# Projections of the first pass on four column tiles of 32 pixels, with the scores of each pair issued alone

## What was changed

Each product of 128 stationary pixels becomes four products of 32 pixels, one on each of four column tiles of 32; each moves the same 496 columns and writes its 32 partitions of the same PSUM bank. The scores are issued for one pair in the middle of every pair from the fifth on, for the pair five behind; the last five pairs' scores follow after the loop.

```diff
+BLOCK = 32
+LAG = KVR - 1

             def project(p, t, c):
-                g, out = p // 2, kv_ps[p % KVPS][:, t, :]
-                px = slice((2 * (p % 2) + t) * W, (2 * (p % 2) + t + 1) * W)
-                pe.matmul(out, hi(c, g)[:, px], wkv_hi[:, c, :], start=c == 0, stop=False)
-                pe.matmul(out, hi(c, g)[:, px], wkv_lo[:, c, :], start=False, stop=False)
-                return pe.matmul(out, lo(c, g)[:, px], wkv_hi[:, c, :], start=False, stop=c == CH - 1)
+                g, x0 = p // 2, (2 * (p % 2) + t) * W
+                products = ((hi, wkv_hi), (hi, wkv_lo), (lo, wkv_hi))
+                for i, (part, weights) in enumerate(products):
+                    for b in range(W // BLOCK):
+                        px = slice(x0 + b * BLOCK, x0 + (b + 1) * BLOCK)
+                        out = kv_ps[p % KVPS][b * BLOCK:(b + 1) * BLOCK, t, :]
+                        mm = pe.matmul(out, part(c, g)[:, px], weights[:, c, :], start=c == 0 and i == 0,
+                                       stop=c == CH - 1 and i == 2)
+                return mm

                     for c in range(CH):
                         mm = project(p, t, c)
-                    if t == 0 and p >= KVR and p % 2 == 0:
-                        scores(p - KVR)
-                        scores(p - KVR + 1)
-                    if t == 0 and p == PAIRS - 1:
-                        scores(p - KVR + 1)
-                        scores(p - KVR + 2)
+                    if t == 0 and p >= LAG:
+                        scores(p - LAG)

-            for p in range(PAIRS - 4, PAIRS):
+            for p in range(PAIRS - LAG, PAIRS):
                 scores(p)
```

## What the kernel has to compute

```python
x0 = x
x = group_norm(x)                       # 32 groups
xs = pixels_by_channels(x)              # [n, 256], n = 16384
q = (xs + pos) @ Wq.T + bq              # 8 heads of 32 channels
k = layernorm((xs + pos) @ Wk.T + bk)   # within a head
v = layernorm(xs @ Wv.T + bv)
scores = einsum("hnd,hne->hde", k, v) / n
out = einsum("hnd,hde->hne", q, scores)
y = x0 + layernorm(out + out)           # over the 256 channels
```

## The kernel as it stood

| | before |
|---|---|
| median time | 387.19 us |
| the profiled execution's own time | 388.46 us |
| its span on the slowest core | 386.7 us |
| spans of the 8 cores | 382.6 to 386.7 us |
| PE busy | 331.8 us (86%) x3956 |
| VectorE (DVE) busy | 318.8 us (82%) |
| ScalarE (ACT) busy | 292.4 us (76%) |
| GpSimd (POOL) busy | 239.1 us (62%) |
| mean granted TensorE clock, cores | 0.930 to 0.948 |

### One profiled run, no edit

The page is one execution under the profiler, slowest core; times in us unless marked ns, Lnnn a source line. Parts: engine busy times, 40 slices in busy tenths (PEclk is TensorE's granted clock), DMA queues, the critical chain, the costliest instruction groups (busy, mean ns, idle before and its releaser), DMA issues.

```text
span 386.7 us, 9985 instructions; the slowest of 8 cores (382.6 to 386.7 us)
## 1 busy us (share of the span) xinstructions
PE 331.8 (86%) x3956; PEld 215.1 (56%) x3956; DVE 318.8 (82%) x702; ACT 292.4 (76%) x581; POOL 239.1 (62%) x256
## 2 busy tenths in 40 slices
PE   2702246999999999999999999979999999999982
PEld 2601112444554554554554554537899999999971
DVE  0798999699889889889888888876889888988893
ACT  1034798499998998989899576433899999999992
POOL 1533276269786886877778665530367666676792
PEclk9865586799999999999999999999999999999998
DMA  7999995055656555555555655567499999999435
GB/s 190 310 327 335 323 322 162 4 115 100 93 89 87 95 87 86 93 88 88 93 88 88 92 88 89 103 177 241 148 285 289 314 298 306 304 304 305 153 133 211
DMA packets 40238, 68.67 MB, mean 178 GB/s; under 512 B 2656, under 2 KB 19552, under 8 KB 40192
## 3 DMA queue, kind: packets, MB, share of 16 engines
q1 hardware_dynamic: 40144, 67.92, 67.7%
q0 software_dynamic: 48, 0.13, 0.1%
HBM read 51.13 MB, written 16.90 MB: 176 GB/s over the span
## 4 chain that ended last, share of the span: by engine, by line
PE 50%; ACT 23%; DMA 14%; DVE 6%; issue 4%; SPq 1%; POOL 0%; DVEq 0%
PE ps L1076 14%; DMA x_image<-x_dram 14%; PE ps L1077 14%; PE ps L1078 14%; ACT sq L863 11%; ACT kv L889 10%; PE ps L1106 6%; ACT ostd L860 2%; DVE orstd L630 2%; DVE stats L414 1%; DVE obn L622 1%; SPq L353 1%; PE ps L1061 1%; DVE sq L617 0%; DVE u L502 0%
## 5 line engine op out<-in xcount | busy, mean ns | idle before, releaser
L1076 PE MATMUL ps<-wkv_hi,x_image 128*128 128x496 f16 x256 | 96.7, 378 | 7.0 <-POOL x_image L970 6.3
L1077 PE MATMUL ps<-wkv_lo,x_image 128*128 128x496 f16 x256 | 96.3, 376 | 0.0
L1078 PE MATMUL ps<-wkv_hi,x_image 128*128 128x496 f16 x256 | 96.3, 376 | 0.0
L522 DVE TENSOR_TENSOR kv<-ps,kvtab 128x992 f32<-128x992 f32 x63 | 74.9, 1190 | 24.1 <-PE ps L1078 23.5
L809 ACT ACTIVATE sq<-kv 128x992 f32<-128x992 f32 x63 | 65.1, 1033 | 26.3 <-DVE kv L522 25.1
L546 DVE TENSOR_REDUCE ssum<-sq 128x32 f32<-128x992 f32 x63 | 71.1, 1130 | 0.0
L1125 PE MATMUL ps<-sq,x_image 128*128 128x256 f16 x256 | 69.8, 273 | 0.2 <-DVE sq L601 0.2
L1127 PE MATMUL ps<-sq,x_image 128*128 128x256 f16 x256 | 69.8, 273 | 0.0
L1126 PE MATMUL ps<-sq,x_image 128*128 128x256 f16 x256 | 69.8, 273 | 0.0
L986 POOL TENSOR_TENSOR kv<-kv,factor 128x512 f32<-128x512 f32 x63 | 66.0, 1048 | 4.9
L992 POOL TENSOR_TENSOR x_image<-x_image,kv 128x1024 f32<-128x1024 f32 x23 | 54.2, 2357 | 23.0 <-ACT kv L889 11.3
(11 more groups left out here) (144 smaller groups left out, 467.8 us busy)
## 6 DMA issues: line engine op xcount, KB each, us to landing
x_image<-x_dram SPq DMA_DIRECT2D x57, 512.0 KB, 11.8
kvtab<-vrow_dram SPq DMA_DIRECT2D x64, 248.0 KB, 5.2
y_dram<-x_image SPq DMA_DIRECT2D x23, 512.0 KB, 4.8
kv<-x_dram SPq DMA_DIRECT2D x4, 512.0 KB, 7.9
y_dram<-kv SPq DMA_DIRECT2D x4, 512.0 KB, 5.8
kvtab<-x_dram SPq DMA_DIRECT2D x3, 512.0 KB, 5.9
y_dram<-kvtab SPq DMA_DIRECT2D x3, 512.0 KB, 4.0
y_dram<-x_image SPq DMA_DIRECT2D x4, 256.0 KB, 3.3
```

What stands on the lines that cost most here:

```text
L522: dve.tensor_tensor(kept_places(kv[q][:]), heads(kv_ps[p % KVPS]), heads(kvtab[p % TABR][:, :, 0:KV]), ALU.add).then_inc(kv_evac, 1)
L1076: pe.matmul(out, hi(c, g)[:, px], wkv_hi[:, c, :], start=c == 0, stop=False)
L1077: pe.matmul(out, hi(c, g)[:, px], wkv_lo[:, c, :], start=False, stop=False)
L1078: return pe.matmul(out, lo(c, g)[:, px], wkv_hi[:, c, :], start=False, stop=c == CH - 1)
```

## On the chip

Slower: a run takes 0.98% more time than it did.

| | before | after |
|---|---|---|
| median time | 387.19 us (386.87 to 388.07, 5 runs) | 392.94 us (389.31 to 410.49, 5 runs) |
| ratio | | 1.0098, 95% interval 1.0073 to 1.0123 |
| the profiled execution's own time | 388.46 us | 389.31 us |
| its spans, 8 cores | 382.6 to 386.7 us | 380.3 to 387.5 us |
| instructions | 9985 | 14593 |

The change makes the kernel 1.0% slower. That ratio rests on the executions of 389.31, 391.79 and 392.94 us and leaves out two, in which cores of one die lay beyond the rest: one of 410.49 us (cores up to 408.7 us, at a granted clock of 0.87) and one of 396.04 us (cores up to 394.3 us, at 0.93). The cores of the three lie far apart, 377.7 to 391.1 us, so the time is that of whichever core was unluckiest.

The account below looks back on a forecast made before the run. TensorE was taken to bound the first pass. Removing switches at 29 batches of scores saves at most 5.8 us; with some kept back by narrow tiles, 4.5 us comes off, giving 382.7 us, range 379 to 410 us.

Parts of the forecast that it names:

- the side that was thought less likely: Whole kernel: slower than before, chance 0.36, against 0.52 for faster and 0.12 for within 0.3%.
- TensorE sets the pace of the first pass: Mid first pass: TensorE busy all 40 us of each stretch, so its time per pair goes through to the end.
- Four narrow products side by side take what one full product takes: Projections: a round of four products of 496 columns on 32-column tiles takes 0.21 us between starts.
- No more switches between full array and column tiles: Around each batch of scores: the switches go, 29 batches x 0.2 us, at most 5.8 us saved.
- The narrow tiles keep some of it back, since four times as many instructions are issued: Projections: issuing more instructions costs part of the gain; four take 43 ns to issue, far below 0.21 us.
- The strongest way to the other side: Projections: 16 ns per round for starts or weight loads, 0.38 us less 0.2 us saved, 30 groups: about 393 us.

## Looking back

### Why the prediction was wrong: the instructions themselves came too late

The forecast was 382.7 us, from a gain of 4.5 us; the median was 392.94 us against 387.19, and the ratio on which the result rests is 1.0% more (interval 0.7 to 1.2%). The time lay inside the range of 379 to 410 us, on the side that was thought less likely.

- **TensorE sets the pace of the first pass: right.** It was busy for the whole of each stretch in mid-pass before the change, and VectorE waited for it before and after.
- **Four narrow products side by side take what one full product takes: right.** A round takes 0.21 us, as a full product did.
- **No more switches between full array and column tiles: right, and worth more than was said.** The prediction put them at 0.2 us for a batch of two pairs, 5.8 us in all, and kept 4.5. Two pairs went from 5.82 to 5.52 us in the undisturbed parts of the pass: 0.30 us, 8.7 us in all. With only the order of the scores changed, on the full array, each pair took 3.00 us instead of 2.91; one way into tiles and back costs 0.18 us, near the 0.2 us of the prediction, and a pair's scores on tiles are quicker too, 0.25 us against 0.31.
- **"The narrow tiles keep some of it back, since four times as many instructions are issued": here it failed.** This term was put at 1.3 us (5.8 less 4.5). It weighed the issue of an instruction, 11 ns, and not its arrival. TensorE's instructions come by DMA in blocks of 256. The change raises them from 88 to 160 for a pair, so a block lasts 4.4 us instead of 8.5. The transfer of the next block starts late beside the 248 KB table load that every pair asks for: at the gaps 2.8 to 5.7 us after the 150th instruction of a block, against 0.5 to 1.8 us where a kernel with as many instructions ran without these loads. The old block then runs out, and TensorE stands still for about 1 us. This is the main cause of the outcome: in mid-pass (90 to 245 us) the late blocks made the pairs of a core 6.2 to 10.1 us longer in the profiled execution, 7.7 us on average, against 7.8 us that the quicker pairs win there. On the slowest core 12 gaps take 9.0 us over the whole pass.
- **The strongest way to the other side, a start or weight load on each narrow product at 393 us: near in the time by luck, wrong in the mechanism.** Rounds of 0.21 us leave no room for it.

What shows the cause: in the kernel after, 128 products and their 128 loads lie between one gap and the next. In the profiles of all kernels with gaps (101 gaps in mid-pass, with tiles and without), TensorE went on 1.20 to 1.62 us after the transfer of its next block had ended, and at the ends of blocks that had no gap the transfer had ended at least 1.19 us before. On the full array, with each product cut into four so that a pair has the same 160 instructions, the gaps came at the same place of a block, with no narrow projections. With the table loads then left out, on the same chip and at a granted clock of 1.00, the gaps in mid-pass went, 401.54 us became 397.61 us, and the spread of the cores fell from 8.4 to 3.6 us.

Four things are not shown. The profiled execution after took only 0.85 us more than the one before; that the further 2.5 to 3.6 us of the two other executions in the ratio are more gaps on their slowest cores is argued from the wide spread of the cores, since those executions have no trace. Why a block's transfer starts late beside the table loads, rather than that it does, no run shows. Narrow tiles without the table loads never ran at a granted clock of 1.00 throughout: they had no gap, but on the two other chips that ran them the tiles had a second price that hid the first. The mean granted clock in mid-pass fell there to between 0.81 and 0.94, below 0.90 on most cores. On one of them the changed kernel took 403.55 to 409.04 us, with all eight cores held up, where the kernel before took 390.63 us in one execution and 392.32 to 401.56 us in six others, in which mostly some cores of one die were held up; the cut full-array products kept 0.99 to 1.00 in mid-pass on every core. The case's own profile shows 1.00 in mid-pass after the change, so the 1.0% there isn't that. And why the first chip held its clock with tiles was not found out.

### What to carry to other kernels

Before cutting products into more and smaller ones, count TensorE's instructions per microsecond, loads included: other DMA work can delay the transfer of a block by several us, and the shorter 256 of them last, the sooner the next block is missed. Here blocks of 8.5 us hid delays of up to 5.4 us, and blocks of 4.4 us did not hide all of those from 2.8 us on. The sign is a gap put down to "issue" that ends at the same place of 256 instructions each time, about 1.4 us after a transfer on the instruction queue has ended. Such gaps differ from core to core, so judge a small gain on the spread of the cores, not on a single one. Where full-array and tiled products alternate, a way into tiles and back cost 0.18 us here, so batch the tiled ones.

### What the runs showed of the hardware that was not expected

- A 16 KB block of instructions takes 0.95 us to move. At a granted clock of 1.00 its transfer started a median of 2.4 to 2.9 us after the 150th instruction of a block with 248 KB loads in the queues, and 1.0 us without them. TensorE could go on no sooner than 1.2 us after the transfer's end.
- Column tiles drew a lower clock on two chips of the three that ran them, on all eight cores (means over the span 0.84 to 0.90). Pairs took 2.76 us at a granted clock of 1.00 and 3.33 us at 0.81. On the same chips the full-array kernels without table loads, with the scores by themselves, and with cut products had means over the span of 0.93 to 0.95 on nearly all cores in their profiled executions; the kernel before lay near 0.90 on some cores of one die in most of its own. The Trainium skill, "TensorE: Matmul & The Clock Gate", section "Seeing it yourself", tells of a peak-current limit that holds a die at 13/16 of the clock, 0.81, when several of its cores run dense products. The level of 0.81 agrees. The number of busy cores alone did not decide it here: in the kernel before all eight cores ran full-array products from 100 to 220 us at 1.00, and tiles met 0.81 far more often than full-array products did.
- Four 32-column products, each moving all 496 columns, run side by side at no loss: 0.21 us a round. Cutting a full product into four of 124 columns cost 0.01 us for the four (0.22 us against 0.21).
